# A four-layer graph network: vector products moved from VectorE to ScalarE, and a table product, clears and normalisation rearranged

## The edit

In layer 3 ScalarE forms `f_r`, by twelve activations of 128 x 24 a unit with a column of the directions as scale, into two slots; VectorE's product is gone, and `cross` moves to where it stood. The table product takes four node blocks by one transpose and one product with a block diagonal `wb4`, with the next transpose issued ahead of the wait. Two contractions (33 and 65 rows) are padded to 128. Four features blocks of the layer 2 node stage are transposed at once, and copied by four smaller copies. `acc` is cleared by GpSimd within the layer norms. The directions are loaded and squared in the second pass of layer 2 (GpSimd), rooted, inverted (VectorE) and multiplied (GpSimd) beside later stages of layer 2; the block that did it ahead of layer 3 is gone.

```diff
@@ layernorm
+                if clear:
+                    @block.gpsimd
+                    def _(pool):
+                        for lo, hi in clear:
+                            pool.memset(acc[lo:hi, :], 0.0)
@@ table product ahead of layer 0, TensorE
+                    turn(0)
                     for g in range(NG):
                         n = min(4, NB - 4 * g)
-                        if g >= 2:
-                            pe.wait_ge(copied, g - 1)
-                        for j in range(n):
-                            last = pe.transpose(ps[g % 2][0:D, j * P:(j + 1) * P], h_nm[:, 4 * g + j, :], ident[:])
-                        last.then_inc(turned, 1)
+                        if g + 1 < NG:
+                            turn(g + 1)
                         pe.wait_ge(copied, g + 1)
                         if g >= 2:
                             pe.wait_ge(rows_out, g - 1)
-                        for j in range(n):
-                            last = pe.matmul(ps[2 + g % 2][:, j * 64:(j + 1) * 64], hT[:, g % 2, j * P:(j + 1) * P],
-                                             wb[:], start=True, stop=True)
-                        last.then_inc(prod, 1)
+                        pe.matmul(ps[2 + g % 2][:, 0:n * 64], hT[0:n * D, g % 2, :],
+                                  wb4[0:n * D, 0:n, :].rearrange("p j f -> p (j f)"), start=True, stop=True).then_inc(prod, 1)
@@ layer 1
-                        v.memset(acc[0:D + 1, :], 0.0)
-            sum_to_nodes(((acc[0:D + 1, :], w_l1[:]),), D + 1, l1_out)
+            sum_to_nodes(((acc[:, :], w_l1[:]),), D + 1, l1_out)
@@ layer 2
-        clear_sum(64)
+                    sp.dma_start(r3, A["rel_t"]).then_inc(rel_in, 16)
+                @block.gpsimd
+                def _(pool):
+                    step = Chain(pool, rel_step)
+                    pool.wait_ge(rel_in, 16)
+                    step(pool.tensor_tensor(r3_sq, r3, r3, ALU.mult))
+                    step(pool.tensor_tensor(n2, r3_sq[:, :, 0], r3_sq[:, :, 1], ALU.add))
+                    step(pool.tensor_tensor(n2, n2, r3_sq[:, :, 2], ALU.add))
...
+                        pe.transpose(ps[g % 2][0:n * D, 0:P], h_nm[:, 4 * g:4 * g + n, :].rearrange("p c f -> p (c f)"),
+                                     ident[:]).then_inc(turned, 1)
...
-                            pe.matmul(ps[2 + g % 2][0:64, 0:CH], m1w[2][:], acc[0:65, g * CH:(g + 1) * CH],
+                            pe.matmul(ps[2 + g % 2][0:64, 0:CH], m1w[2][:], acc[:, g * CH:(g + 1) * CH],
...
+                        for j in range(min(4, NB - 4 * g)):
+                            last = a.copy(big[64:96, (g * 4 + j) * P:(g * 4 + j + 1) * P], ps[g % 2][j * D:(j + 1) * D, 0:P])
+                        last.then_inc(copied, 1)
@@ layer 3, block ahead of the loop
-                    sp.dma_start(r3, A["rel_t"]).then_inc(loaded, 16)
-                    step(v.tensor_tensor(sq, r3, r3, ALU.mult))
-                    v.tensor_reduce(n2, sq, AX_X, ALU.add).then_inc(summed, 1)
-                    v.wait_ge(rooted, 1)
-                    step(v.reciprocal(n2, root))
-                    step(v.tensor_tensor(r3, r3, n2.unsqueeze(2).broadcast_to([P, NT, 3]), ALU.mult))
@@ layer 3, ScalarE, spreads
+                        wait_units(a, dot_done, i, u, 2)
+                        wait_units(a, x_done, i, u, 2)
+                        for j in range(TJ):
+                            for k in range(3):
+                                a.activation(f_r[:, u % 2, j, :, k], rows[:, u, j, 8:32], ACT.Copy,
+                                             scale=r3[:, bass.ds((i * BU + u) * TJ + j, 1), k])
+                        a.copy(r[:, u % 2], r3[:, bass.ds((i * BU + u) * TJ, TJ), :]).then_inc(f_r_done, 1)
@@ layer 3, VectorE
-                            v.tensor_tensor(f_r[:].rearrange("p j v (o k) -> p j (v o) k", k=3),
-                                            rows[:, u, :, 8:32].unsqueeze(3).broadcast_to([P, TJ, 24, 3]),
-                                            r[:, u % 2].unsqueeze(2).broadcast_to([P, TJ, 24, 3]), ALU.mult).then_inc(f_r_done, 1)
-                            unit, drain = staged(((sum_b, 1), (f_by_r, 0), (direct, 1), (cross, 0), (dot, 0),
+                            unit, drain = staged(((sum_b, 1), (cross, 0), (direct, 1), (dot, 0),
```

More of the change, by code:

```diff
@@ L192, in build @@
         wz = sb("wz", [64, 64])
-        wb = sb("wb", [D, 64])
+        wb4 = sb("wb4", [P, 4, 64])
         cols = sb("cols", [P, 32])
         w2x = sb("w2x", [65, D])
-        w_l1 = sb("w_l1", [D + 1, D + 1])
+        w_l1 = sb("w_l1", [P, D + 1])
         bias_l1 = sb("bias_l1", [P, D])
-        m1w = [sb(f"m1w{k}", [65, 64]) for k in range(3)]
+        m1w = [sb(f"m1w{k}", [65 if k < 2 else P, 64]) for k in range(3)]
         c_rows = sb("c_rows", [1, 2, 64])
@@ L253, in _ @@
                 load(wz[D:2 * D, :], A["L0_gnn_W1"][2 * D:3 * D, :])
-                load(wb[:], A["L0_gnn_W1"][D:2 * D, :])
+                for j in range(4):
+                    load(wb4[j * D:(j + 1) * D, j, :], A["L0_gnn_W1"][D:2 * D, :])
                 load(w2x[0:64, :], A["L0_gnn_W2"])
@@ L314, in _ @@
                 step = Chain(v, dve_step)
-                for t in (cols, x_nm, w_l1, m2w[2], w2m):
+                for t in (cols, x_nm, w_l1, m1w[2], m2w[2], w2m, wb4):
                     step(v.memset(t[:], 0.0))
@@ L371, in _, with layernorm @@
                                             in1=c[:, :, 0:8], op0=ALU.mult, op1=ALU.add))
[L374 to L381, removed]
+        def layernorm(clear=()):
             d = big[:, 0:NB * D].rearrange("p (c f) -> p c f", f=D)
@@ L539, in build @@
         with ExitStack() as own:
-            hT = local(own, "hT", [D, 2, 4 * P], F32)
+            hT = local(own, "hT", [P, 2, P], F32)
             rows = local(own, "rows", [P, NB, 64], F32)
@@ L552, in _, with turn @@
                 def _(pe):
+                    def turn(g):
+                        n = min(4, NB - 4 * g) * D
+                        if g >= 2:
+                            pe.wait_ge(copied, g - 1)
+                        pe.transpose(ps[g % 2][0:n, 0:P], h_nm[:, 4 * g:4 * g + n // D, :].rearrange("p c f -> p (c f)"),
+                                     ident[:]).then_inc(turned, 1)
+                    turn(0)
                     for g in range(NG):
                         n = min(4, NB - 4 * g)
-                        if g >= 2:
-                            pe.wait_ge(copied, g - 1)
-                        for j in range(n):
-                            last = pe.transpose(ps[g % 2][0:D, j * P:(j + 1) * P], h_nm[:, 4 * g + j, :], ident[:])
-                        last.then_inc(turned, 1)
+                        if g + 1 < NG:
+                            turn(g + 1)
                         pe.wait_ge(copied, g + 1)
@@ L570, in _ @@
                     for g in range(NG):
-                        n = min(4, NB - 4 * g)
+                        n = min(4, NB - 4 * g) * D
                         a.wait_ge(turned, g + 1)
@@ L574, in _ @@
                             a.wait_ge(prod, g - 1)
-                        a.copy(hT[:, g % 2, 0:n * P], ps[g % 2][0:D, 0:n * P]).then_inc(copied, 1)
+                        a.copy(hT[0:n, g % 2, :], ps[g % 2][0:n, 0:P]).then_inc(copied, 1)
                     a.wait_ge(codes_ready, 1)
@@ L830, in build @@
         sum_to_nodes(((acc[0:D, :], None),), D, l0_out)
-        layernorm()
+        layernorm(((0, 64), (64, P)))
         def mixed_sum(i, k):
@@ L1135, in build @@
         recycle()
-        layernorm()
+        layernorm(((0, 64),))
         store_table(h_table, h_nm[:])
@@ L1501, in build @@
         fold(64, 64, m1w[1][0:64, :], 5, 6, c_rows[:, 0, :], m1w[1][64:65, :])
-        clear_sum(64)
         sq_sum = big[:, 0:2 * TJ * 64]
+        r3 = by_edge[:].rearrange("p (t k) -> p t k", k=3)
+        r3_sq = big[:, 2 * TJ * 64:2 * TJ * 64 + 3 * NT].rearrange("p (t k) -> p t k", k=3)
+        n2 = big[:, 2 * TJ * 64 + 3 * NT:2 * TJ * 64 + 4 * NT]
         PAIRS = 4
@@ L1521, in build @@
             z1_in = sems("z1_in")
-            (hots, z_done, scaled, z2_done, squared, sq_added, summed, added, set_up) = [sem(s) for s in (
-                "hots", "z_done", "scaled", "z2_done", "squared", "sq_added", "summed", "added", "set_up")]
+            (hots, z_done, scaled, z2_done, squared, sq_added, summed, added, set_up, rel_in, rel_step) = [
+                sem(s) for s in ("hots", "z_done", "scaled", "z2_done", "squared", "sq_added", "summed", "added", "set_up",
+                                 "rel_in", "rel_step")]
             with nc.Block() as block:
@@ L1638, in _ @@
                     v.wait_ge(sq_added, UNITS // 2)
+        own_length = ctx.enter_context(ExitStack())
+        length = local(own_length, "length", [P, NT])
         with ExitStack() as own:
@@ L1642, in build @@
             column = local(own, "column", [P, 1])
+            rooted = sem("length_rooted")
```

(53 more changed lines are left out.)

## The computation

```python
h = relu(layernorm(x)); x = x + L0(h)   # e = [h[src], h[dst], edge_attr]; relu(e @ W1 + b1) @ W2 + b2; segment max
h = relu(layernorm(x)); x = x + L1(h)   # normalised by degrees, segment sum, @ weight
h = relu(layernorm(x)); x = x + L2(h)   # three batch norms over edges, segment sum, three over nodes
h = relu(layernorm(x)); x = x + L3(h)   # below

def L3(features, dist, rel_vec):        # features: 8 scalars and 8 vectors of 3 per node
    R = relu(dist[:, None] @ w1 + b1) @ w2 + b2         # per edge: weights between the 8 + 8 channels
    r = rel_vec / norm(rel_vec)
    Y = spherical_harmonics(r)                          # orders 0, 1, 2
    Fj = features[src]
    # message: for every pair of orders, sum over channels of R * (Y coupled with Fj):
    # in the kernel by products of each vector with r (dot, cross) and with r again
    return zeros.at[dst].add(msg)
```

## Baseline

| what | of the span |
|---|---|
| PE (TensorE) busy | 8222.4 us, 88% |
| DVE (VectorE) busy | 6785.1 us, 73% |
| POOL (GpSimd) busy | 5878.0 us, 63% |
| ACT (ScalarE) busy | 2349.5 us, 25% |
| mean granted clock of TensorE | 0.936 |
| clear of `acc` (64 x 12672) by VectorE ahead of the second pass of layer 2, L379 | 10.6 us |
| 25 groups of the table product ahead of layer 0 | from 70.0 us to 158.0 us |
| node product of layer 2, L1689 | from 6679.6 us to 6748.8 us |

### Its profile

The page is one execution under the profiler, slowest core; times in us unless marked ns, Lnnn a source line. Parts: engine busy times, 40 slices in busy tenths (PEclk is TensorE's granted clock), DMA queues, the critical chain, the costliest instruction groups (busy, mean ns, idle before and its releaser), DMA issues. The chain is left out here.

```text
span 9347.6 us, 186902 instructions
## 1 busy us (share of the span) xinstructions
PE 8222.4 (88%) x46089; PEld 3928.4 (42%) x46425; DVE 6785.1 (73%) x15902; ACT 2349.5 (25%) x6051; POOL 5878.0 (63%) x6028
## 2 busy tenths in 40 slices
PE   4888888888599999995999999978759999999998
PEld 3333333333344444444444444466424444444443
DVE  4666666666666666664555555588769999999998
ACT  1222222222000000000111111134334444444444
POOL 2777777777477777772777777600026666666665
PEclk9889888988799999996999999999779999999999
DMA  3322323322322222231333333433111111111112
GB/s 79 67 67 68 67 67 66 67 67 65 32 42 42 41 41 42 41 39 29 76 77 74 76 77 74 72 89 100 45 30 36 35 35 35 35 35 35 35 35 34
DMA packets 687540, 506.54 MB, mean 54 GB/s; under 512 B 377900, under 2 KB 531309, under 8 KB 687342
## 3 DMA queue, kind: packets, MB, share of 16 engines
q1 hardware_dynamic: 464430, 404.31, 16.9%
q0 software_dynamic: 192512, 99.64, 9.5%
q10 hardware_dynamic: 30528, 1.74, 0.2%
HBM read 436.89 MB, written 68.10 MB: 54 GB/s over the span
## 5 line engine op out<-in xcount | busy, mean ns | idle before, releaser
L1840 POOL DMA_INDIRECT rows<-h_table,idx x1664 | 1571.6, 944 | 812.2 <-issue 781.6
L508 POOL DMA_INDIRECT rows<-h_table,idx x1664 | 1643.2, 988 | 601.4 <-issue 493.4
L946 POOL DMA_INDIRECT rows<-h_table,idx x1344 | 1361.1, 1013 | 512.8 <-issue 366.7
L1321 POOL DMA_INDIRECT rows<-h_table,idx x1344 | 1279.6, 952 | 568.5 <-issue 393.9
L1337 PE MATMUL banks<-big 128*128 128x512 bf16 x6132 | 1381.1, 380 | 36.3 <-DVE big L1448 18.9
L968 PE MATMUL banks<-big 128*128 128x512 bf16 x6132 | 1385.2, 380 | 9.5 <-issue 0.4
L1896 PE MATMUL banks<-w2m,hid 128*128 128x384 f32 x3328 | 1270.2, 513 | 87.8 <-ACT hid L1851 77.0
L1337 PEld LDWEIGHTS banks<-big 128*128 128x128 bf16 x6300 | 604.3, 98 | 744.5 <-issue 54.3
L968 PEld LDWEIGHTS banks<-big 128*128 128x128 bf16 x6300 | 605.4, 99 | 703.8 <-issue 8.0
L799 DVE TENSOR_TENSOR_SCAN run<-keep,run,banks 32x512 f32<-32x512 f32 x415 | 525.5, 1266 | 481.3 <-PE banks L714 480.4
L1448 DVE TENSOR_SCALAR big<-code_row,group_code 128x512 bf16<-128x512 int16 x2100 | 658.6, 381 | 295.8 <-DMA code_row<-codes_dram 295.8
(11 more groups left out here) (258 smaller groups left out, 11820.8 us busy)
## 6 DMA issues: line engine op xcount, KB each, us to landing
rows<-h_table,idx POOLq DMA_INDIRECT x6016, 2.5
dst_b<-in_dst_row SPq DMA_DIRECT2D x416, 128.0 KB
z<-z_dram SPq DMA_DIRECT2D x416, 128.0 KB, 2.6
dist<-in_dist SPq DMA_DIRECT2D x416, 128.0 KB
feat<-in_eaT SPq DMA_DIRECT2D x752, 64.0 KB
z_dram<-z SPq DMA_DIRECT2D x336, 128.0 KB, 2.3
keep<-keep_dram SPq DMA_DIRECT2D x416, 64.0 KB
by_edge<-in_eaT SPq DMA_DIRECT2D x416, 64.0 KB, 1.8
```

The source lines that it names most:

```text
L508: pool.indirect_dma_start(out=rows_of(u, j), out_offset=None, in_=table, in_offset=bass.IndirectOffsetOnAxis(ap=idx[:, u // 2, (u % 2) * T ...
L946: pool.indirect_dma_start(out=rows[:, u, j, :], out_offset=None, in_=h1_table, in_offset=bass.IndirectOffsetOnAxis(ap=idx[:, u // 2, (u % ...
L1321: pool.indirect_dma_start(out=rows[:, u // 2, j, u % 2, :], out_offset=None, in_=h_table, in_offset=bass.IndirectOffsetOnAxis(ap=idx[:, u ...
L1840: pool.indirect_dma_start(out=rows[:, u, j, :], out_offset=None, in_=h_table, in_offset=bass.IndirectOffsetOnAxis(ap=idx[:, u // 2, (u % 2 ...
```

## Expected

VectorE was taken to set layer 3's loop, then to be level with ScalarE. Savings of 95 us in the loop and 130 us outside it gave 9133 us, 8 times in 10 between 9060 and 9230 us.

## Measured

Run time went down by 2.8%.

The changed kernel takes 9095.47 us (median of four runs, 9090.06 to 9100.54), against 9358.81 us for the kernel before: 263 us less, a ratio of 0.9721 (95% interval 0.9704 to 0.9738). The profiled execution has a span of 9096.4 us where the one before had 9347.6 us, 251.2 us less.

The account below looks back on a forecast made before the run.

Parts of the forecast that it names:

- VectorE sets the loop, and falls to 5.31 us a unit: Layer 3's loop: VectorE sets 5.68 us a unit; without its product, 0.37 us start to start, about 5.31 us.
- ScalarE's activations start every 0.20 to 0.21 us, and its work comes to 5.2 to 5.3 us: Layer 3's loop: twelve added activations take 2.45 us in all, on top of about 2.77 us of ScalarE work a unit.
- the case in which the change is slower: Layer 3's loop: a dynamic scale holds each activation 0.333 us, ScalarE 6.8 us a unit, about 9690 us; slower chance 0.05.
- Two level engines together take 5.45 us, so the loop gains 95 us: Layer 3's loop: VectorE and ScalarE level, GpSimd and TensorE close behind; 0.23 us saved in 416 units, 95 us.
- An allowance of 0.14 us: Layer 3's loop: 5.45 us a unit taken, though VectorE alone was put at about 5.31 us.
- The table product saves 52 us: Table product, 25 groups: 3.5 us a group falls to 1.4 us with one transpose and one product issued ahead.
- The node product of layer 2 saves 28 us because of fewer transposes: Layer 2's node product, set by TensorE: 2.75 us a group falls to about 1.6 us with a quarter of the transposes.
- The directions' block saves 38 us: Directions' block, from its load at 6897.8 us to its last product's end at 6935.5 us: goes, 38 us saved.
- the clear in layer 2 12 us: Layer 2: the clear saves 12 us.
- What was moved beside other work is free: Outside layer 3's loop: the forecast's 130 us counts savings only, with no cost for moved work.

## Review

### Why the prediction was right, and where its sum was wrong

The time lies inside the range, the direction is right, and the gain of 263 us is 38 us more than the 225 us that were forecast. The main cause is layer 3's loop: VectorE set its pace, and one of its products, 0.37 us a unit, went to ScalarE. The loop took 2353.1 us before and 2213.0 us after, 140 us of a span that fell by 251 us. With the loop alone put back as it was, the product on VectorE, it took 2355.3 us and the kernel 1.6% more than the changed one. That the total came so near is in part luck: the loop and the table product were forecast too small, and a cost outside the loop was left out.

- VectorE sets the loop, and falls to 5.31 us a unit. Right in the mechanism: by its gathers the loop went from 5.66 to 5.32 us a unit, 0.34 of the 0.37 us.
- ScalarE's activations start every 0.20 to 0.21 us, and its work comes to 5.2 to 5.3 us. Right: 0.206 us and 5.22 us. A scale whose address comes from a register doesn't hold an activation for its full 0.31 us; the case in which the change is slower fell with that.
- Two level engines together take 5.45 us, so the loop gains 95 us. Wrong, and the largest miss: 0.34 us a unit came back, 140 us. An allowance of 0.14 us for two engines that wait for each other was added without a row that showed it. The results and the direction tile have two slots each, so ScalarE forms the products of the next unit while VectorE is still at the present one, and an engine that is 0.1 us below the pace costs nothing. With eight activations a unit in place of twelve the kernel kept its time (ratio 0.9721 both times), and the 0.8 us became idle time of ScalarE.
- The table product saves 52 us. Mis-sized: its groups went from 3.6 to 0.7 us, not to 1.4 us, and the first gather comes 68 us earlier.
- The node product of layer 2 saves 28 us because of fewer transposes. The stage up to the next network product lost 36.6 us, and the mechanism was only part of it: the product padded to 128 rows brought TensorE from half its clock to full clock (granted 0.50 and 1.00). With the rows back at 65 and all else changed, the clock stayed at 0.50 and the stage took 56.65 us in place of 33.3 us.
- The directions' block saves 38 us, the clear in layer 2 12 us. Right as far as they go: from the end of the layer norm to the loop it was 38 us less, and the clear's stretch 13.6 us less.
- What was moved beside other work is free. This step failed. It stood in the sum as nothing, and it cost some 38 us. The savings listed above come to some 156 us, where the profiles have 111 us less outside the loop; most of what is left of the difference is a stretch between layers 0 and 1 that was 8 us longer in this one execution than in others.

The first part of that cost, 23 us by the stretches between the loops, is the clears of the accumulator in the layer norms. GpSimd's memset held up a VectorE instruction of 128 x 98 for about 7 us in three layer norms; with the clears beside the table stores that follow, it took 0.21 us again and the kernel 17 us less. In layer 1 there was nothing to win in exchange: the clear before ran on VectorE while a table store of some 40 us was under way.

The second part is the second pass of layer 2, which took 560.7 us before and 576.5 us after. VectorE's timeline in the changed kernel, early in that pass:

```profile
6054.97 0.69 DVE L1631 TENSOR_TENSOR z<-banks,tenth 128x512 f32<-128x512 f32 x1 [10.70 <-ACT tenth L1585]
6055.58 4.27 DVE L1617 TENSOR_TENSOR oh<-iota,dst_rel 128x512 f32<-128x512 f32 x1
...
6060.37 3.02 DVE L1617 TENSOR_TENSOR oh<-iota,dst_rel 128x512 f32<-128x512 f32 x1
6063.31 4.67 DVE L1642 TENSOR_TENSOR big<-big,z_sq 128x512 f32<-128x512 f32 x1
```

GpSimd's timeline in the same time:

```profile
6050.72 8.59 POOL L1545 TENSOR_TENSOR big<-by_edge 128x5040 f32<-128x5040 f32 x1 [47.42 <-DMA by_edge<-in_rel_t]
6059.38 3.46 POOL L1546 TENSOR_TENSOR big<-big 128x1680 f32<-128x1680 f32 x1
6062.92 4.52 POOL L1547 TENSOR_TENSOR big<-big 128x1680 f32<-128x1680 f32 x1
```

Three VectorE instructions that take 0.7 us elsewhere take 4.27, 3.02 and 4.67 us, and each ends 0.5 us after a GpSimd one has ended. Besides, the load of the directions stands first in the queue of loads:

```profile
6040.64 0.34 SPq L1537 DMA_DIRECT2D by_edge<-in_rel_t  x1
...
6051.56 0.29 PE L1572 MATMUL banks<-c,ones 128*128 128x128 bf16 x1 [11.96 <-DMA z<-z_dram]
```

TensorE's first product of the pass started 10.9 us after the queue's first load, against 4.5 us in the kernel before. Both are read from the traces; no run with one of them undone was made.

The Trainium skill's page "SBUF — State Buffer", section "SBUF: two separate sides", says that VectorE and GpSimd share a port pair as an exclusive lock, held for a whole instruction, which concerns a VectorE operation in a two-port mode, or one with two SBUF inputs against a GpSimd operation that reads SBUF. The trace agrees in the kinds that occur here: the memset, which reads nothing, held the TENSOR_SCALAR of 128 x 98 (7.23 us; at 128 x 3136 this operation runs at twice the rate of a TENSOR_TENSOR, 1.79 us against 3.42 us) and let the TENSOR_TENSOR of 128 x 3136 pass at 3.42 us; GpSimd's TENSOR_TENSOR held VectorE's with two SBUF inputs (4.27 us) and let the one that reads a PSUM bank pass (0.69 us).

One thing more about VectorE's pace. With ScalarE's activations kept and VectorE multiplying once more into a tile that nothing reads, only about half of the product's 0.37 us came back (ratio 0.9802 against 0.9721). In that run the step from the add of a unit's window to the next product took 0.13 us, in the changed kernel 0.29 us, in the kernel before 0.21 us. The trace also holds VectorE's register and semaphore instructions, which the profile's views leave out. In the changed kernel that product starts 45 ns after the end of the last of them (44 to 47 ns in eight units of ten); with the extra product they have ended by then, and it starts straight behind the add. So some 0.16 us of the changed kernel's 5.32 us seem to be VectorE's own bookkeeping, which a longer row of arithmetic ahead hides. No run with fewer such instructions was made.

### What to carry to other kernels

When a product moves from the engine that sets the pace to one that becomes level with it, and both ends have two slots, take the product's start-to-start time as the gain (here 0.34 of 0.37 us came), and look for the row that shows a wait before taking anything off. Work that is put "beside" other work has a price that its own row doesn't show: look at what VectorE runs while GpSimd has the work, and which load it stands ahead of in its queue; put GpSimd's clears beside a store and not beside VectorE's arithmetic. In a stage that TensorE sets, read the granted clock first: at 0.50 another shape of the product may shorten the stage more than fewer instructions do (here 23.3 us against 13.8 us).

### What the runs showed of the hardware

- A product of 65 rows and 500 columns kept the clock at 0.50 through 56.65 us in which TensorE was busy all the time; the same product padded with zeros to 128 rows, with the same transposes between, ran at 0.92 on the mean and 1.00 from its third group on, and a pair of products fell from 1.93 us to 1.05 us.
- A GpSimd memset of 10.65 us delayed a VectorE instruction of 0.21 us until it had ended, while VectorE's reduction and products of 3.42 us ran beside it at their usual time.
- ScalarE activations of 24 columns with a scale column at an address from a register take 0.313 us each and start every 0.206 us; four of 64 columns with such a bias column start every 0.24 us.
